# SyncE's loads and stores reordered, and fewer, larger stores of the sums and of the diagonal image

## The edit

The stores of the sums and the diagonal loads are issued at other places of SyncE's tick: the loads between the store of r and the wait for it, the sums between the stores of T and the wait for them. The sums of one q leave in one DMA of 32 partitions, both halves of `s_st` whole, where there were two (32 and 8 partitions); `scr_s` has rows for both, and is loaded back by four DMAs for each chunk. The image in DRAM is laid out by units u first, so that one store takes all 128 partitions and 8 steps: 12 stores for half a chunk, where there were 48 of 16 partitions and 16 steps.

```diff
+S_LOADS = 1 + GT
-A_STORES = 6 * U
+A_STORES = 6 * 2
-SOUT = 16 * 2 * Q
+SOUT = 16 * Q
-WROW = U * BLK * F
+WROW = BLK * F
-IMG = KL * SKEW
+IMG = U * KL * SKEW
-    scr_s = nc.dram_tensor("scr_s", (CH, R1, P, GP), F32, kind="Internal").ap()
+    scr_s = nc.dram_tensor("scr_s", (CH, 2 * GT, K, P, GP), F32, kind="Internal").ap()
...
+def load_sums(sp, dst, scr_s, c, signal):
+    sp.dma_start(dst[0:GT * K], scr_s[c, 0:GT].rearrange("t x b g -> (t x) b g")).then_inc(signal, 16)
+    for t in range(GT):
+        r = GT * K + F8 * t
+        sp.dma_start(dst[r:r + F8], scr_s[c, GT + t, 0:F8]).then_inc(signal, 16)
...
                 if part >= A_FROM:
-                    rows = scr_d[SEG * h:SEG * h + SEG].rearrange("s (k x) -> s k x", k=KL)
+                    rows = scr_d[SEG * h:SEG * h + SEG].rearrange("s (p x) -> p s x", p=P)
                     for i in range(part - A_FROM, A_STORES, SEG - A_FROM):
-                        m, u = divmod(i, U)
-                        x = m * WROW + u * BLK * F
-                        sp.dma_start(rows[:, :, x:x + F].rearrange("s k f -> k s f"),
-                                     a_split[KL * u:KL * u + KL, A_OF[m]]).then_inc(a_out, 16)
+                        m, s0 = i // 2, SEG // 2 * (i % 2)
+                        sp.dma_start(rows[:, s0:s0 + SEG // 2, m * WROW:m * WROW + F],
+                                     a_split[:, A_OF[m], s0:s0 + SEG // 2]).then_inc(a_out, 16)
...
-                image = scr_d[at(b)].rearrange("o (w x) -> (o w) x", w=KL // BLK)
+                image = scr_d[at(b)].rearrange("o (u w x) -> (o w) u x", u=U, w=KL // BLK)
                 for w in range(KL // BLK):
-                    rows = image[w:w + 1, 0:TERMS * BLK * WROW].rearrange("o (r u x) -> (o r) u x", r=TERMS * BLK, u=U)
+                    rows = image[w, :, 0:TERMS * BLK * WROW].rearrange("u (r x) -> r u x", r=TERMS * BLK)
                     sp.dma_start(block_of(slot, w), rows).then_inc(diag_in[slot], 16)
 
             def tick(c, h, t, par, part=None):
-                b = t - 1
-                if on(c, b):
-                    sp.wait_ge(rz_ready, after(c, b, 1, 1))
+                m, k, d = t - 1, t - 2, t + 1
+                if on(c, m):
+                    sp.wait_ge(rz_ready, after(c, m, 1, 1))
                     sp.dma_start(scr_r, rz[:].unsqueeze(1).to_broadcast([P, F8, G])).then_inc(r_out, 16)
-                    sp.wait_ge(r_out, after(c, b, 16, 16))
+                if on(c, d):
+                    load_diagonals(c, d, 1 - par)
+                if on(c, m):
+                    sp.wait_ge(r_out, after(c, m, 16, 16))
...
-                b = t + 1
-                if on(c, b):
-                    load_diagonals(c, b, 1 - par)
-                    sp.wait_ge(split_seq, after(c, b, KPL, KPL))
+                if on(c, d):
+                    sp.wait_ge(split_seq, after(c, d, KPL, KPL))
                     for s, m0, n in T_STORES:
...
-                    sp.wait_ge(t_out, after(c, b, 16 * len(T_STORES), 16 * len(T_STORES)))
+                if on(c, k):
+                    sp.wait_ge(s_sb, after(c, k, 1, 1))
+                    sp.sem_inc(sp_turn, 1)
+                    for q in range(Q):
+                        row = k % STEPS + K * q if isinstance(k, int) else k + K * q
+                        dst = scr_s[bass.ds(chunk_of(c, k), 1), :, :, bass.ds(row, 1)]
+                        sp.dma_start(dst.rearrange("o t x b g -> x (o t) (b g)"),
+                                     s_st[K * q:K * q + K].rearrange("p r (t n) -> p (r t) n", t=GT)).then_inc(s_out, 16)
+                if on(c, d):
+                    sp.wait_ge(t_out, after(c, d, 16 * len(T_STORES), 16 * len(T_STORES)))
                     sp.sem_inc(sp_turn, 1)
                     sp.dma_start(t_rows[1 - par][:],
                                  scr_t[1 - par].rearrange("(u k) m g -> (k m) u g", k=KL)).then_inc(t_in[1 - par], 16)
-                b = t - 2
-                if on(c, b):
-                    sp.wait_ge(s_sb, after(c, b, 1, 1))
-                    for q in range(Q):
...
-                        sp.dma_start(dst[0:K], s_st[K * q:K * q + K, 0].rearrange("p (t n) -> p t n", t=GT)).then_inc(s_out, 16)
-                        sp.dma_start(dst[K:F], s_st[K * q:K * q + F8, 1].rearrange("p (t n) -> p t n", t=GT)).then_inc(s_out, 16)
```

## The program it belongs to

```python
def _cin(inputs, params):                 # inputs (512, 40, 32)
    res, outs = inputs, []
    for wq, wk, wv, cw in params:         # two layers, 200 outputs each
        phi = jnp.einsum('bfk,bgk->bkfg', inputs * wk, res * wq)
        alpha = jax.nn.softmax(phi, axis=2)                  # over f
        x = alpha * jnp.transpose(inputs * wv, (0, 2, 1))[:, :, :, None]
        out = jnp.einsum('bkc,cj->bjk', x.reshape(Bb, Kk, -1), cw[0])
        outs.append(out); res = out
    return jnp.concatenate(outs, axis=1).sum(axis=-1)        # (512, 400)
z = _cin(e, ...)
h = jnp.concatenate([z, dense_ctx], axis=1)
h = relu(h @ W_top1 + b_top1); h = relu(h @ W_top2 + b_top2); y = h @ W_top3
```

## Where the time went without the edit

| what | value |
| --- | --- |
| time, median of 3 runs | 2959.32 us (2956.37 to 2965.01) |
| profiled execution, its own time / its span | 2961.5 us / 2959.5 us |
| PE busy | 2608.1 us, 88% of the span |
| DVE, ACT, POOL busy | 2119.1, 1827.2, 1937.0 us |
| mean granted TensorE clock | 0.98 |
| PE idle before the logits (L786), ended by the load of `t_rows` | 94.5 us, 92 times |
| packets of the hardware DMA queue, share of 16 engines | 853457, 57.3% |
| first 48 image stores, issued from 68.09 us on | 24.72 us |

### Its profile

The page is one execution under the profiler, slowest core; times in us unless marked ns, Lnnn a source line. Parts: engine busy times, 40 slices in busy tenths (PEclk is TensorE's granted clock), DMA queues, the critical chain, the costliest instruction groups (busy, mean ns, idle before and its releaser), DMA issues. The chain is left out here.

```text
span 2959.5 us, 88292 instructions
## 1 busy us (share of the span) xinstructions
PE 2608.1 (88%) x32220; PEld 1880.4 (64%) x32220; DVE 2119.1 (72%) x1564; ACT 1827.2 (62%) x4246; POOL 1937.0 (65%) x1489
## 2 busy tenths in 40 slices
PE   0599999999998999998998999999989899896599
PEld 0466677666666666666666676666666666664497
DVE  3497898878777788777877788777877888774200
ACT  0376777767666676666766777666766677664100
POOL 5898776657888666567887666667887666661000
PEclk9899999999999999999999999999999999998699
DMA  4566666665655565565665665556656665567670
GB/s 114 132 155 151 154 165 161 157 154 151 156 141 147 147 163 152 142 148 150 157 150 135 156 162 145 149 144 153 164 135 148 149 160 151 139 151 171 145 165 0
DMA packets 860455, 434.38 MB, mean 147 GB/s; under 512 B 574256, under 2 KB 856960, under 8 KB 858673
## 3 DMA queue, kind: packets, MB, share of 16 engines
q1 hardware_dynamic: 853457, 425.20, 57.3%
q0 software_dynamic: 6560, 3.39, 0.9%
HBM read 242.45 MB, written 196.49 MB: 148 GB/s over the span
## 5 line engine op out<-in xcount | busy, mean ns | idle before, releaser
L611 DVE TENSOR_TENSOR ex<-ex,ps_r 128x2000 f32<-128x2000 f32 x512 | 1114.9, 2219 | 314.0 <-ACT ps_r L689 312.1
L669 ACT ACTIVATE ex<-ps_phi 128x400 f32<-128x400 f32 x2560 | 1123.6, 515 | 125.1 <-PE ps_phi L786 124.0
L786 PE MATMUL ps_phi<-t_rows,reused 128*128 128x200 bf16 x5120 | 673.8, 257 | 166.0 <-DMA t_rows<-scr_t 94.5
L786 PEld LDWEIGHTS ps_phi<-t_rows,reused 128*128 128x128 bf16 x5120 | 451.3, 123 | 406.5 <-ACT ex L669 227.1
L849 PE MATMUL ps_o<-reused,xt 128*128 128x200 f32 x3328 | 672.7, 341 | 0.0
L498 POOL TENSOR_TENSOR reused<-reused 128x1600 f32<-128x1600 f32 x128 | 462.6, 3614 | 291.0 <-DVE reused L641 290.2
L797 PE MATMUL ps_z<-ex,zsel 128*32 128x200 f32 x10240 | 650.8, 344 | 0.2 <-ACT ex L669 0.2
L849 PEld LDWEIGHTS ps_o<-reused,xt 128*128 128x128 f32 x3328 | 552.6, 193 | 1.7
L815 PE MATMUL ps_s<-ex,vst 128*32 128x200 f32 x8192 | 401.4, 336 | 52.2 <-DVE ex L611 51.7
L678 ACT COPY xt<-ps_phi 128x384 f32<-128x384 f32 (+2 forms) x512 | 246.2, 481 | 310.6 <-PE ps_phi L839 308.3
L839 PE MATMUL ps_phi<-ident,reused 128*128 128x128 f32 (+1 forms) x1664 | 292.5, 290 | 117.5 <-POOL reused L498 106.8
(11 more groups left out here) (71 smaller groups left out, 1870.0 us busy)
## 6 DMA issues: line engine op xcount, KB each, us to landing
scr_r<-rz SPq DMA_DIRECT2D x128, 800.0 KB
r_rows<-scr_r SPq DMA_DIRECT2D x256, 400.0 KB
t_rows<-scr_t SPq DMA_DIRECT2D x128, 400.0 KB, 3.5
reused<-scr_d SPq DMA_DIRECT2D x512, 80.0 KB
scr_t<-t_split SPq DMA_DIRECT2D x256, 150.0 KB
scr_s<-s_st SPq DMA_DIRECT2D x512, 25.1 KB
scr_t<-t_split SPq DMA_DIRECT2D x128, 100.0 KB
scr_d<-in_blank SPq DMA_DIRECT2D x2, 5140.0 KB, 21.3
```

What stands on the lines that cost most here:

```text
L611: nc.vector.tensor_tensor(e, e, ps_r[qh][:, 0:2 * G].unsqueeze(1).to_broadcast([P, FG, 2 * G]), ALU.mult).then_inc(norm_done, 1)
L669: nc.scalar.activation(ex[par][:, j, 2 * qh:2 * qh + 2, :].rearrange("p q g -> p (q g)"), slot("p", p)[:, 0:2 * G], ACT.Exp).then_inc(ex_r ...
L786: mm = nc.tensor.matmul(slot("p", p)[:, i * G:i * G + G], a_diag[par][:, q * KH + kh, fg:KL * F:FG], t_rows[par][:, q * KH + kh, :], start ...
```

## Forecast, written ahead of the run

SyncE's in-order queue was taken as the bound; about 8 us leaving its loop make TensorE the bound, gaining 230 us in steps and 0 to 10 at the start, less some idle for extra packets: 2755 us, range 2700 to 2830.

## Measured

The kernel now needs 4.5% less time.

The changed kernel took 2823.14 us (2819.18 to 2831.42, 8 runs), the kernel before 2957.92 us beside it (8 runs): a ratio of 0.955, 95% interval 0.9534 to 0.9566. The time is inside the range of the prediction, near its upper end, and 68 us above the predicted 2755.

What follows compares the result with a forecast made beforehand.

Steps and rivals of the forecast that it cites:

- What bounds the kernel: Steady part: SyncE's one in-order queue, not TensorE, is the bound; it waited 200.7 and 122.7 us of 1000 for stores.
- TensorE as the new bound: Steady steps: with the queue's loop shortened, TensorE becomes the bound, with a step near 18.7 us.
- The prediction's other case: Image steps: if TensorE's busy 19.1 us is real work, a step takes 19.4 us and the gain is 160 us.
- The gain of the steps: Steady steps: 80 image steps gain 2.7 us each and 48 others 0.3, 230 us; 160 us in the cautious case.
- What leaves the queue's loop: SyncE's loop of 19 to 21 us loses about 8: diagonals 2.6, sums' issues about 2, image issues about 1.7, sums moved.
- The start: First image: 36 of 48 stores fall out of 24.72 us, but TensorE also waits for GpSimd; gain 0 to 10 us.
- The extra packets of the sums: Sums' stores: all 32 rows of both halves, about 290 more small packets a step, take some idle back; no size given.
- The way to the other side: DMA queues: diagonals and sums delay r and T loads by 3 us beyond the gain; about 2990 us, slower chance 0.03.

## Looking back

### Why the prediction was right, and where its sum was off

**What bounds the kernel: right.** The prediction said that SyncE's in-order queue, and not TensorE, sets the step, since that queue waited 200.7 and 122.7 us of 1000 for its own stores and for hardly anything else. Only the order of that queue was changed in one run (sizes, layouts and number of transfers as before), and it took 2760.84 us where the kernel before took 2940.87 on the same chip, a ratio of 0.9382. This is the main cause of the measured gain: the diagonal loads and the stores of the sums are issued during two waits, and no longer between them. After the whole change the queue waits 236.1 us of 1000 for VectorE's reciprocals, and TensorE is busy 111.04 of 111.93 us in six steps.

**TensorE as the new bound: right, the floor slightly higher than forecast.** The prediction took 18.7 us a step. About half of the steps take 18.3 to 18.6, but the mean is 18.98, since some steps still wait or run at a lower clock: at a loop's end TensorE idled for 5.0 us, and the granted clock was on average 0.94 and 0.91 of the full 2.4 GHz in the two steps about that gap. The prediction's other case, that TensorE's busy 19.1 us of an image step is all real work, did not hold: it is 18.5 us now for the same matmuls.

**The gain of the steps: mis-sized.** It was put at 80 image steps x 2.7 us and 48 others x 0.3, 230 us. Over the whole profile image steps went from 20.97 to 18.94 us and the others from 19.27 to 19.07: 80 x 2.03 + 46 x 0.20 = 172 us. Of the missing 58 us, about 34 come from one stretch of six image steps at 21.4 us that stood for all 80, whose mean was 0.4 us less, and about 19 from the 18.94 us that stand in place of 18.7. With the order alone the image steps take 18.69 us, on a chip that is 0.6% faster: a part of these 19 us is what the new sizes cost.

**What leaves the queue's loop: right in sum, wrong as a list of gains.** About 8 us were counted as leaving the loop. The mean step fell by 1.4 us, and the queue now waits 4.5 us a step for the reciprocals and 1.3 for other compute engines, 7.2 us together. Not all of them were of use. With the diagonal loads moved alone the ratio is 0.9701, since 1.6 us a step came back as a longer wait for the T stores. The fewer, larger transfers, counted as some 3.7 us, were of no use once the order had opened the loop: all of them together turn 0.9382 into 0.955. On one chip, added to the new order, the new sums alone (the four stores with unread rows, and the four loads) took 37 us more (2797.8 against 2760.84) and the new image alone 7.6 (2768.42). In the old order the new sizes bring 0.9688.

**The start: the wrong sign.** The prediction expected 0 to 10 us less, from 36 fewer stores of the first image. The first reciprocals came 4.9 us later. The twelve stores took 16.91 us to issue where the 48 took 24.72: a quarter of the issues, with the same bytes in the same short rows, saved a third of the time. GpSimd's load of the next ids, issued while they were, was awaited for 8.6 us instead of 2.9. With the old image stores in the changed kernel that wait is 2.7 us again and the delay nearly gone (TensorE's first wait for GpSimd 94.1 us instead of 98.7, and 93.6 in the kernel before). That the larger stores hold up the ids is read from the traces with either image; what they hold them up with was not tested.

**The end: left out.** The prediction had no term for the loads that bring the sums back, one a chunk before and four after, three of them of 8 partitions. The time after the last full step grew by 20.8 us in the changed kernel. With the load alone cut into 96, 8, 8 and 8 rows, and all else as in the run with the order alone, the time after the last full step went from 245.4 to 268.8 us and the ratio from 0.9382 to 0.9489. In the drain, where the last steps leave the pipeline, the store and the loads of the reciprocals stand behind that load. In the changed kernel the store needed 43.5 us to land, where it needed 30.2 with the order alone, and TensorE stood still for 40.1 us (30.6 in the kernel before). The packet records show what the cut does: 120 rows of 34304 bytes go 15 at a time in 2.6 us each, but in three loads of 8 rows they go 8 at a time and take 4.8 to 6.8 us each, while the DMA engines together move 82 GB/s where they moved 237 for the 96 rows. The Trainium skill's "DMA: Bandwidth & Descriptors", in "Why a DMA increments its semaphore by 16 and not by 1", says that a DMA issued from SyncE runs on the largest number of engines up to 16 that divides the slowest dimension of both its sides, from the lowest-numbered on; by that, 96 partitions take 16 engines, 120 take 15, and 8 take 8, the same 8 each time. The 16, 15 and 8 rows in progress at once agree, though no record names the engines. The same page, in "Queues, rings and completion order", says that each DMA engine takes up the descriptors of one issuer in order, and the 43.5 us of a store of 800 KB behind the load agree. Why a row takes more than twice as long in the small loads stays open.

**The extra packets of the sums: right in sign, not worked out.** The rows that nobody reads were expected to give some idle time back. The terms of the prediction give 2959 - 230 - (0 to 10), about 2724 us, and the 31 us up to 2755 stand for this term without a working. That these 31 us come near what the new sums cost in all is luck, since most of that cost is the load at the end. With the old image stores on one chip, the 126 steps took 2379.3 us with the new sums and 2368.4 with the old ones, so the unread rows and the four large stores cost 11 us there. It shows in the wait for the T stores: 63.4 us of 1000 in the changed kernel, and 2.3 with the old sums. This cost and the slower end make the ratio 0.955 instead of 0.9413.

**The way to the other side** (diagonals and sums ahead of the reciprocal and T loads delay these more than the freed issue time gains) is at work but small. The delay shows as the 1.6 us a step by which the wait for the T stores grew with the diagonal loads moved alone; TensorE's waits for the T load fell from 94.5 to 26.7 us in all.

### What to carry to other kernels

When an in-order DMA issuer waits almost only for its own transfers, add up its loop and put independent issues into its waits; do this first, and then ask whether larger transfers are still worth anything, since here, once the next engine set the step, they only added their own costs. A move out of one wait can lengthen the next, so look at all the waits of the loop and not only at the one that was filled. A new layout is paid for where it is read back: count the partitions of every DMA, in the start and in the drain too, as an 8-partition load behind which others queue cost more here than the issues that it came with saved. And take the length of a step from all the steps, not from one stretch.

### What the runs showed of the hardware

- Cutting one load of 120 partitions (4020 KB) into 96, 8, 8 and 8 made TensorE's gap behind it grow from 27.5 to 40.7 us, with the same bytes and the same layout. The 120 rows were moved 15 at a time, in 2.6 us each; the rows of the small loads 8 at a time, in 4.8 to 6.8 us each. The share of busy DMA time stayed at 0.93, so it does not show the loss; the 82 GB/s do.
- Four times fewer image stores of the same bytes did not issue four times faster: 12 took 16.91 us, 48 took 24.72 us. Issued in a burst, a store of 128 partitions and 8 steps held the queue for 1.4 us on average; a lone one in a later step took 0.58 us.
- What stands just before a load changes how long it takes to issue. The four diagonal loads of the old image took 2.55 us behind the loads of the reciprocals, and 3.56 to 4.38 us right behind their store of 800 KB (3.56 in the order alone, 4.38 with the diagonals moved alone). Those of the new image took 1.81 us and 3.11 us in the same two places.
